# Layer 0 of a four-layer model from its slots on: unrolled engine programs against programs with engine loops

## What was changed

From the slots on, the five engine programs of layer 0 become loops whose bodies hold two chunks, two steps or four quads, with counts and addresses taken from the loop's register. The convolution has two Toeplitz buffers in place of three, so that buffer and step have the same parity. VectorE copies the columns of the normed tokens that a step uses into a small tile with two places (`take`), and TensorE reads its weights from there. GpSimd no longer waits for convolution steps between its row transfers. The hidden tile has two places in place of three, the buffer for returning rows four in place of three, the last quad is filled up to four blocks (72 blocks for 71), and a chunk of the output projection follows every second quad. VectorE's low parts of the experts' weights come behind the products of the first shared chunk.

```diff
-XR, YR = 3, 4
-AHEAD = 3
+XR, YR = 4, 4
+
+
+def of_two(n):
+    return n // 2, n % 2
...
+    u_now = sb("conv_u_now", [P, 2, 2, CH, BATCH])
...
-    toe = [a.rearrange("p (c t) -> p c t", c=CH) for a in (powers_then_rows[:], shared[:, 0:CH * SEQ],
-                                                          shared[:, CH * SEQ:2 * CH * SEQ])]
+    toe = [a.rearrange("p (c t) -> p c t", c=CH) for a in (powers_then_toeplitz[:], shared[:, 0:CH * SEQ])]
...
-    sg, h = sb("ex_sg", [P, 2, CHUNK]), sb("ex_h_sb", [P, 3, IT, CHUNK])
+    sg, h = sb("ex_sg", [P, 2, CHUNK]), sb("ex_h_sb", [P, 2, IT, CHUNK])
...
+            lagged = bass.AP(tensor=k.kpad.tensor, offset=0, ap=[[CH * KPAD, STEPS], [1, P], [KPAD, CH], [1, SEQ]])
+
+            def toeplitz(step):
+                a, m = step
+                sp.dma_start(toe[m].unsqueeze(1), lagged[sl(a * 2 + m, 1)].rearrange("s p c t -> p s c t")).then_inc(t_in[m], 16)
+
+            def store_y(step):
+                a, m = step
+                sp.wait_ge(y_copied, a * 2 + m + 3)
                 for j in range(4):
-                    sp.dma_start(yv[s, j], ysb[32 * j:32 * j + BATCH, s % 2]).then_inc(y_stored[s % 2], 16)
+                    sp.dma_start(yv[sl(a * 2 + m, 1), j].rearrange("s b g t -> (s b) g t"),
+                                 ysb[32 * j:32 * j + BATCH, m]).then_inc(y_stored[m], 16)
 
...
-            for s in range(STEPS):
-                if s + 3 < STEPS - 1:
-                    toeplitz(s + 3)
-                if s == STEPS - 3:
-                    toeplitz(STEPS - 1)
-                store_y(s)
+            with sp.Fori(0, STEPS // 2 - 1) as i:
+                for m in range(2):
+                    sp.wait_ge(c_mm, i * 2 + m + 1)
+                    toeplitz((i + 1, m))
+                    store_y((i, m))
+            for m in range(2):
+                store_y((STEPS // 2 - 1, m))
...
-                        step = (n * TILES + t) // TPC - 3
-                        if t % TPC == 0 and step > 0:
-                            pool.wait_ge(c_mm, step)
...
+            with pool.Fori(0, QUADS // 4) as j:
+                for r in range(4):
+                    send_outs((j, r))
...
             high_parts(1)
-            for c in range(NCH):
-                for it in range(IT):
-                    silu(c * IT + it)
-                if c == 0:
-                    second_norm(range(TILES // 2, TILES))
-                if c >= 3:
-                    copy_y(c - 3)
-            for s in range(NCH - 3, STEPS):
-                copy_y(s)
...
+            silus(0)
+            second_norm(range(TILES // 2, TILES))
+            silus(1)
+            act.wait_ge(slots_ready, 2)
+            for c in (2, 3):
+                silus(c)
+                copy_y(of_two(c - 2))
+            with act.Fori(0, NCH // 2 - 2) as i:
+                for m in range(2):
+                    silus(i * 2 + m + 4)
+                    copy_y((i + 1, m))
+            with act.Fori(0, (STEPS - NCH) // 2 + 1) as i:
+                for m in range(2):
+                    copy_y((i + NCH // 2 - 1, m))
...
+            def convolve(step):
+                a, m = step
+                pe.wait_ge(t_in[m], a * 16 + 16)
+                pe.wait_ge(u_taken, a * 4 + m * 2 + 2)
+                pe.wait_ge(y_copied, a * 2 + m + 1)
...
+                    pe.matmul(o, u_now[:, m, 0, c, :], toe[m][:, c, :], start=True, stop=False, skip_group_check=True)
+                    ins = pe.matmul(o[:, 0:P], u_now[:, m, 1, c, :], toe[m][:, c, P:SEQ], start=False, stop=True,
...
-            for c in range(NCH):
-                gate_up(c)
-                if c == 1:
-                    pe.wait_ge(wds_in, 16)
-                if c:
-                    down(c - 1)
-                if c >= 2:
-                    convolve(c - 2)
-            down(NCH - 1)
-            for s in range(NCH - 2, STEPS):
-                convolve(s)
...
+            gate_up(0)
+            gate_up(1)
+            pe.wait_ge(wds_in, 16)
+            shared_down((0, 0))
+            pe.wait_ge(slots_ready, 2)
+            pe.wait_ge(k_copied, 2)
+            with pe.Fori(0, NCH // 2 - 1) as i:
+                for m in range(2):
+                    gate_up(i * 2 + m + 2)
+                    shared_down((i + m, 1 - m))
+                    convolve((i, m))
+            shared_down((NCH // 2 - 1, 1))
+            with pe.Fori(0, (STEPS - NCH) // 2 + 1) as i:
+                for m in range(2):
+                    convolve((i + NCH // 2 - 1, m))
...
+            def columns_of(first_quad, quads):
+
+                _, columns = nc.values_load_multi_w_load_instructions(
+                    expert_map[0:1].rearrange("p b i -> p (b i)")[:, sl(first_quad * (TPC * IT), quads * TPC * IT)],
+                    engines=(mybir.EngineType.PE,), min_val=0, max_val=NE * INTER + P,
+                    skip_runtime_bounds_check_because="a count of at most NE ends, times INTER, and a half")
+                return [columns[n * TPC * IT:(n + 1) * TPC * IT] for n in range(quads)]
+
+            def routed_down(quad, own):
+                a, r = quad
+                pe.wait_ge(out_copied, a * 4 + r + 1)
+                down(r % 2, a * 8 + (NCH + r + 1) * IT, own)
+
+            def routed(quad, own, following, last, last_own):
+                a, r = quad
+                pe.wait_ge(q_lo, a * 4 + r + 1)
+                gate_up_rows(quad, own, 0)
+                if following is not None:
+                    turn_rows(following)
+                if last is not None:
+                    routed_down(last, last_own)
+                gate_up_rows(quad, own, 1)
...
+            pe.wait_ge(y_copied, STEPS + 2)
+            pe.wait_ge(acc_done, NCH + 1)
+            turn_rows((0, 0))
+            beta_sums()
+            own, = columns_of(0, 1)
+            pe.wait_ge(q_lo, 1)
+            gate_up_rows((0, 0), own, 0)
+            turn_rows((0, 1))
+            beta_out()
+            gate_up_rows((0, 0), own, 1)
+            pe.wait_ge(bias_ready, 1)
+            with pe.Fori(0, (QUADS - 2) // 4) as j:
+                w0, w1, w2 = columns_of(j * 4, 3)
+                routed((j, 1), w1, (j, 2), (j, 0), w0)
+                routed((j, 2), w2, (j, 3), (j, 1), w1)
+                project_out((j, 0))
+                w2, w3, w4 = columns_of(j * 4 + 2, 3)
+                routed((j, 3), w3, (j + 1, 0), (j, 2), w2)
+                routed((j + 1, 0), w4, (j + 1, 1), (j, 3), w3)
+                project_out((j, 1))
+            last, own = columns_of(QUADS - 2, 2)
+            routed(of_four(QUADS - 1), own, None, of_four(QUADS - 2), last)
+            routed_down(of_four(QUADS - 1), own)
...
+            def take(step):
+                a, m = step
+                if not isinstance(a, int):
+                    dve.wait_ge(c_mm, a * 2 + m - 1)
+                for n, half in enumerate(u):
+                    dve.tensor_copy(u_now[:, m, n], half[:, :, sl(a * (2 * CH) + m * CH, CH)].rearrange("p b c -> p c b")
...
+            def quad_gated(quad, following):
+                a, r = quad
+                gated(r % 2, 0, a * 8 + (NCH + r) * IT, a * 4 + (NCH + r - 1))
+                if following is not None:
+                    rows_low(following)
+                gated(r % 2, 1, a * 8 + (NCH + r) * IT + 1, None)
...
+            dve.wait_ge(rows_blank, 16)
+            shared_gated((0, 0))
+            low_part(2)
             low_parts(1)
-            for c in range(NCH):
-                for it in range(IT):
-                    gated(c, it)
-                if c + 2 < NCH:
-                    low_part(c + 2)
-                if c == NCH - 2:
-                    map_blocks()
-                if c:
-                    add(c - 1)
-            add(NCH - 1)
+            shared_gated((0, 1))
+            for c in range(3, NCH):
+                low_part(c)
+            dve.wait_ge(u_ready, TILES)
+            for m in range(2):
+                take((0, m))
+            with dve.Fori(0, NCH // 2 - 1) as i:
+                for m in range(2):
+                    shared_gated((i + 1, m))
+                    add((i, m))
+                    take((i + 1, m))
+            for m in range(2):
+                add((NCH // 2 - 1, m))
+            map_blocks()
             fold()
...
+            with dve.Fori(0, (STEPS - NCH) // 2) as i:
+                for m in range(2):
+                    take((i + NCH // 2, m))
+            dve.wait_ge(acc_done, NCH + 1)
...
+            for q in range(1, 5):
+                quad_gated(of_four(q), of_four(q + 1))
+                if q % 2 == 0:
+                    residual((0, q // 2 - 1))
+                    add_out((0, q // 2 - 1))
+            with dve.Fori(0, (QUADS - 6) // 4) as j:
+                for r in range(4):
+                    quad_gated((j + 1 + (r + 1) // 4, (r + 1) % 4), (j + 1 + (r + 2) // 4, (r + 2) % 4))
+                    if r % 2:
+                        residual((j + 1, r // 2))
```

(153 more changed lines are left out.)

188 lines of the change are left out of this document (78 added, 110 removed).

## What the kernel has to compute

```python
xn = _layernorm(x, axis=-1)
x = x + _L0_attn_ref(xn, ...) + _L0_ffn_ref(xn, ...)
...
def _L0_attn_ref(x, ...):
...
    def step(h, u):
        h = dA * h + dB * u[..., None]
        y = jnp.einsum('dn,bdn->bd', C_param, h) + D_param * u
        return (h, y)
    h0 = jnp.zeros((x.shape[0], x.shape[2], dA.shape[1]), x.dtype)
    _, ys = jax.lax.scan(step, h0, jnp.swapaxes(xn, 0, 1))
    y = jnp.swapaxes(ys, 0, 1)
    y = jnp.einsum('btd,ed->bte', y, W_out) + b_out
    return residual + y
...
    def _swiglu(x, wg, wu, wd):
        return jax.nn.silu(x @ wg) * (x @ wu) @ wd
```

## Baseline

| what | value |
| --- | --- |
| time, median of 3 runs | 1333.96 us (1332.44 to 1338.23) |
| the profiled execution | 1332.56 us, span 1330.8 us |
| PE busy, share of the span | 83% |
| DVE busy | 59% |
| ACT busy | 46% |
| POOL busy | 28% |
| instructions executed | 27194 |

### One profiled run, no edit

One profiled execution on the slowest core, in us unless ns is written; L12 is line 12 of the kernel. 1 busy time (PEld: TensorE's weight loads), 2 busy tenths in 40 slices (PEclk: granted clock), 3 DMA queues, 4 the chain that ended last, 5 costly groups with the idle time before them and its releaser, 6 DMA issues. The chain is left out here.

```text
span 1330.8 us, 27194 instructions
## 1 busy us (share of the span) xinstructions
PE 1110.0 (83%) x9107; PEld 654.8 (49%) x9107; DVE 786.9 (59%) x1485; ACT 611.2 (46%) x1083; POOL 370.1 (28%) x491
## 2 busy tenths in 40 slices
PE   5587488787848999976969999999987599999696
PEld 2355278673524555543644555555544255555342
DVE  8731035421746888842467666666665588886344
ACT  5511133331515666651226566655544266656364
POOL 2356325543023444446003000000000144444102
PEclk9688699898968999997979999999988599999798
DMA  9457633414632333252000000000016133332002
GB/s 299 164 158 243 209 97 121 137 50 113 227 124 67 89 95 90 82 145 63 0 1 1 1 0 0 0 0 0 0 64 229 56 86 89 89 92 59 1 1 63
DMA packets 163130, 113.28 MB, mean 85 GB/s; under 512 B 16223, under 2 KB 156131, under 8 KB 162546
## 3 DMA queue, kind: packets, MB, share of 16 engines
q1 hardware_dynamic: 158738, 103.41, 25.9%
q0 software_dynamic: 4320, 8.93, 1.9%
HBM read 72.25 MB, written 36.30 MB: 82 GB/s over the span
## 5 line engine op out<-in xcount | busy, mean ns | idle before, releaser
L1526 DVE TENSOR_REDUCE at_mx<-banks 128x12 f32<-128x1536 f32 x128 | 225.1, 1759 | 82.4 <-PE banks L1394 79.6
L1510 ACT ACTIVATE at_p<-banks 128x512 f32<-128x512 f32 x384 | 213.9, 593 | 79.9 <-PE banks L1403 79.2
L1360 POOL TENSOR_SCALAR_AFFINE_SELECT at_p<-at_p 128x512 f32<-128x512 f32 x256 | 162.1, 634 | 259.4 <-ACT at_p L1510 256.7
L1403 PE MATMUL banks<-at_qbl,at_kst 128*128 128x512 f16 x384 | 129.8, 390 | 16.9 <-ACT at_p L1510 15.3
L1351 POOL COPY at_va<-v_all 128x256 f32 (+1 forms) x32 | 12.7, 397 | 311.8 <-PEq L1377 311.8
L477 POOL DMA_INDIRECT expert_outs<-ex_x_lo,rows_back_to x71 | 71.8, 1012 | 96.3 <-ACT ex_x_lo L574 78.7
L1756 PE MATMUL banks<-f_h_hi,w_hi_h 128*128 128x512 f16 x256 | 97.0, 379 | 0.0
L1757 PE MATMUL banks<-f_h_lo,w_hi_h 128*128 128x512 f16 x256 | 97.0, 379 | 0.0
L1758 PE MATMUL banks<-f_h_hi,w_lo_h 128*128 128x512 f16 x256 | 97.0, 379 | 0.0
L990 DVE TENSOR_TENSOR ex_h_sb<-ex_sg,banks 128x512 f32<-128x512 f32 (+1 forms) x52 | 35.3, 682 | 99.0 <-remote 33.0
L1413 PE MATMUL banks<-at_p,at_va 128*32 128x256 f32 x1024 | 85.5, 394 | 7.2 <-POOL at_p L1360 2.2
(11 more groups left out here) (385 smaller groups left out, 2316.2 us busy)
## 6 DMA issues: line engine op xcount, KB each, us to landing
gate_up_then_toeplitz<-kernel_padded SPq DMA_DIRECT2D x11, 1024.0 KB
at_qst<-at_q_stacked SPq DMA_DIRECT2D x32, 256.0 KB, 2.9
at_ksc<-at_k_stacked SPq DMA_DIRECT2D x32, 256.0 KB, 3.2
at_kst<-at_k_stacked SPq DMA_DIRECT2D x32, 256.0 KB, 2.8
at_qbl<-at_q_stacked SPq DMA_DIRECT2D x128, 64.0 KB, 1.9
ssm_powers<-kernel_padded SPq DMA_DIRECT2D x5, 1024.0 KB
expert_rows<-ex_h_sb SPq DMA_DIRECT2D x1, 5112.0 KB, 15.7
ssm_powers<-expert_rows SPq DMA_DIRECT2D x17, 260.0 KB
```

Source lines behind the costliest of these rows:

```text
L1360: pool.affine_select(out=blk, in_=blk, compare_op=ALU.is_ge, fill=0.0, base=0, pattern=[[0, 4], [1, P]], channel_multiplier=-1).then_inc(p ...
L1403: pe.matmul(o, kst[m][:, g, kt * P:kt * P + P], qbl[m][:, g, :, qt * P:qt * P + P], start=True, stop=True).then_inc(t_mm, 1)
L1510: act.activation(dst, k.ps[:, T_B[(g * 3 + n) % 2], :].rearrange("p (j q) -> p j q", j=4), ACT.Exp, scale=scale).then_inc(p_ready, 1)
L1526: dve.tensor_reduce(mx[:, :, g * 4:g * 4 + 4].rearrange("p n j -> p j n"), k.ps[:, 0:4, 0:3 * P].rearrange("p j (n t) -> p j n t", t=P), A ...
```

## Timing with the edit

Run time went up by 4.8%.

| what | before | after |
| --- | --- | --- |
| time, median (lowest to highest), same chip | 1331.68 us (1325.46 to 1338.71) | 1394.89 us (1392.23 to 1400.02) |
| the profiled execution | 1332.56 us, span 1330.8 us | 1392.54 us, span 1390.8 us |

The changed kernel is slower, by a ratio of 1.0479 [1.0451, 1.0507], or 63 us. The forecast was 1313 us.

A forecast was written before the change was run, and what follows sets the result against it. TensorE was taken to set the pace from 47 to 320 us, partly idle on late code. Gains of 35 us less costs of 4, 9 and 1 left 21 us less: 1313 us, range 1291 to 1331.

The forecast's parts named there:

- idle time named "issue": TensorE idle time without a releaser, 47 to 320 us, read as written-out code arriving late; loops should remove it.
- 8 us in the convolution steps: Gain from loops at the two products of a convolution step, 8 of 15.3 us idle.
- 8 us at the down product: Gain from loops at the down product, where TensorE idled 8.3 us without a releaser.
- 10 us estimated on ScalarE and VectorE: Gain from ending late code on these engines, which holds TensorE up through waits that show as remote.
- 15.3 us of such idle time: Idle before a convolution step's two products; only 8 us counted, since later steps wait for Toeplitz loads anyhow.
- Unpaced rows I take as even: GpSimd's row transfers without waits for convolution steps: taken as neither gain nor loss.
- Two Toeplitz buffers taken as even: Two convolution Toeplitz buffers: taken as neither gain nor loss in the main sum.
- the expected gain at the quads' first product (4 us): First of a quad's three products: loops save half of its 7.9 us idle, 4 us.
- the reading of the expert numbers: Quads: expert numbers read nine times in place of six, up to 1.3 us each, 4 us lost.
- The predicted 9 us for waits on registers: Quads: ten register waits each, about 0.5 us exposed a quad, 9 us lost for 18 quads.
- The low parts of the weights behind the first shared chunk: Moving the low parts of the weights behind the first shared chunk: about 5 us gained.
- The other side: Strongest way to slower: ten steps lose 20 us, register arithmetic 27 us, giving 1351 us; chance of slower 0.08.

## Afterwards

### Why the prediction was wrong

**The main cause.** The change took away GpSimd's waits between the row transfers. Its indirect transfers then followed one another every 1.26 us for 75 us, with no longer distance than 1.9 us between two starts, and while they did, TensorE got to start a matmul only every 0.7 to 3.5 us and SyncE needed 7 us for four stores that took it 2 us once the transfers were over. (ScalarE and VectorE ran next to nothing; whether they were slowed themselves or only waited for TensorE was not told apart.) Taking those waits alone out of the kernel before, with everything else written out as it was, cost 45 us (1379.68 against 1334.4 us, ratio 1.0344 [1.0294, 1.0394]). Giving the changed kernel a pause of 0.3 us before each transfer brought it back to the time of the kernel before (ratio 1.0000 [0.9977, 1.0022]). The loops with the old waits were 17 us slower than before (ratio 1.0126 [1.0082, 1.0170]); 45 and 17 make up the 63 us. Part of the 17 is the same crawl, since the old waits came too late to break up the first transfers.

**What was ruled out.** It is not that the DMA engines were full: while TensorE crawled, from 100 to 139 us, the row queue was the only one with packets, at 17% of the DMA engines' time. It is not a backlog: letting at most four transfers be under way left the time at 1398.24 us, and GpSimd waited 2.0 us in all for landings. It is not late code: the kernel with everything written out showed no crawl when its transfers were spaced, the second pass of the changed loop's body crawled like the first, and no instruction queue moved a packet from 100 to 139 us. It is not the slower clock: in the written-out kernel without the waits TensorE ran only 16 matmuls from 69 to 77 us while the granted clock was still 0.98 (2.4 GHz). Later in the crawl it was 0.50 (1.2 GHz), but there a matmul took 0.58 us in place of 0.38 while the gaps before it were 2 to 3 us; the clock fell after TensorE had run short of work. By what mechanism the transfers hold up the other engines' issue stays open; no run here shows it. Nor does a run tell whether it is the wider distance between transfers that helps or the clearing instruction that makes it.

**The step that failed: idle time named "issue" was read as written-out code arriving late, which loops would cure.** That reading carried most of the gain: 8 us in the convolution steps, 8 us at the down product, 10 us estimated on ScalarE and VectorE. A look at GpSimd in the same microseconds would have brought it down. In the kernel before, one convolution step took 9 us (68 to 77 us). Its stretch began 11 us after the transfers had come to follow each other without a break, had TensorE's matmuls at multiples of 0.7 us, and ended 2 to 3 us after GpSimd paused at 73.4 us. With the transfers spaced and the code still written out, the same stretch had TensorE busy 8.00 of 8 us, and no idle time named "issue" before the step's products was left in the list of waits. The Trainium skill's page "Runtime: NRT & Kernel Launch" (Instruction fetch mechanics) says that crossing an instruction block is "mostly hidden"; the written-out kernel with spaced transfers agrees, with 23.00 busy of 23 us (77 to 100 us). The same page warns that a taken branch outside the fetched window forces a fetch stall; once the transfers were over, the looped code ran 27.42 busy of 30 us, so no stall of a size that matters here shows in that stretch.

Not all of the 15.3 us of such idle time before the steps' products was this crawl. By the timeline 4.7 us lie in that stretch and 2.2 us in a second one of the kind (138 to 146 us). Another 6.6 us lie before two steps (at 124.0 and 137.9 us) whose Toeplitz loads had been issued only 8.0 and 7.6 us earlier; they may be waits for these loads, which is not shown.

**"Unpaced rows I take as even" was the term that decided.** Sending the rows without those waits was put at zero, without a reason, and measured 45 us. The waits looked like a way to share DMA bandwidth; what they in fact did was break up the transfers.

**Two Toeplitz buffers taken as even: right within 2 us.** With the same pause of 0.6 us before each transfer, the steps ended at 140.5 us in loops with two buffers and at 138.5 us written out with three.

**The quads: a gain expected, a loss found.** The stage from the load of the rows to the gather took 155.9 us before, and 161.8 to 165.0 us in the five kernels with loops; the two other written-out kernels took 152.1 and 154.4 us. With the same pause of 0.6 us it took 163.8 us in loops and 154.4 us written out, 9.4 us more. So the expected gain at the quads' first product (4 us) and the share of late code there did not appear.

The 8.3 us at the down product did shrink: TensorE's idle time before it in this stage is 9.0, 7.4 and 7.1 us in the three written-out kernels and 2.4 us in the five with loops. But it was not TensorE's code arriving late. The longest part, in the kernel before, comes at the end of eight results that GpSimd sent off 1.28 us apart (301.2 to 311.1 us), and it waited for VectorE:

```profile
310.59 2.92 PE L692 MATMUL banks<-w_Wd,ex_h_sb 128*128 x12 [5.74 <-issue]
```

VectorE started on the product's input only at 309.80 us, though what it needs for that was ready from ScalarE at 307.4 and from TensorE at 304.9. Whether the transfers of the results held VectorE up there, or late code did, is not shown, since no run spaced these transfers.

Of the loss, the reading of the expert numbers is estimated at about 5 us. In the kernel before, from a projection product to the next quad's product takes 0.97 us where nothing is read and 2.52 us where numbers are; in the changed kernel eight such places with a read took 1.55 to 2.57 us, 2.11 on average. The change reads them ten times in place of six (the prediction counted nine), and four more at 1.15 to 1.55 us are 4.6 to 6.2 us. The predicted 4 us were near. In the timeline of TensorE after, the projection product and the one behind the read (2.45 us apart):

```profile
292.74 1.13 PE L753 MATMUL banks<-w_W_out,conv_chunk 128*128 128x128 f32 x8
295.19 0.28 PE L794 MATMUL banks<-ex_x_hi,w_hi_g 128*128 128x128 f16 x1 [1.31 <-ACT ex_sg L541]
```

The predicted 9 us for waits on registers did not show as waits. The rest of the loss shows as busy time: with the pause of 0.6 us TensorE was busy 130.96 us of the stage in loops and 123.94 written out, for 18 products more; why is not shown.

**The low parts of the weights behind the first shared chunk: right.** Before, TensorE idled 4.14 and 3.52 us around the first shared products; after, 3.23 us once. That is 4.4 us, and 5 were predicted.

**The other side, as the prediction saw it,** was 1351 us through two buffers, 20 us, and register arithmetic, 27 us by a price of 1.5 us a quad that no row shows. The measured loss was larger and came in the main from neither. The loops with the old waits did take 1351.7 us, but not by that path: part of their loss was the crawl, and two buffers cost little.

### What to carry to other kernels

Idle time that a profile puts down to "issue" on several engines at once may have a common cause, so look at what the one engine that keeps its pace is doing before blaming code delivery. A wait that seems only to ration bandwidth may be what keeps an indirect transfer stream from slowing the other engines: take such a wait out alone first, and if the loop's structure demands that it go, put a short pause in its place (here 0.3 us per transfer was enough, and 0.6 us made the stream itself the limit). Price the removal of a wait from the stretches in which it did not hold, since the kernel before had two in its own trace.

### What the runs showed of the hardware that was not expected

- While indirect transfers from GpSimd ran one each 1.26 us, TensorE and SyncE issued slowly from about 10 us after that pitch had begun (8.5 us in the trace after, 11.2 us in the one before); matmuls then started at multiples of 0.7 us from each other, with gaps that grew from 0.3 to 2.9 us. At one each 1.57 us, with a clearing instruction between them, no such stretch was seen.
- The crawl outlasts the transfers. In the kernel after, the last one was issued at 135.88 us, the DMA engines moved 0 GB/s from 139 to 145 us, and TensorE still ran only 7 matmuls in those 6 us.
- A single wider distance does not end it: two starts 1.9 us apart, at 95 and 116 us of the trace after, left TensorE crawling. In the trace before it ended within a distance of 4.8 us (72.46 to 77.28 us).
- Spacing helps although the transfers stay the same in number and size: the changed kernel took 1394.89 us with its 64 transfers 1.26 us apart, and 1336.77 us with the same 64 a third of a microsecond further apart.
